# Offset and clip of the quantised tokens of groups 2 to 5 on GpSimd instead of VectorE

## The diff under test

The pass that subtracts the constant and clips (`quantised`) goes from VectorE to GpSimd for groups 2 to 5; groups 0 and 1 stay. It signals a new semaphore, `qb_late_ready`, for which TensorE's transposes of these groups and ScalarE's first copy of a projection now wait. GpSimd's queue gets the passes between its small root operations.

```diff
@@ GpSimd
-            for g in range(G):
+            def inverse_rms(g):
                 pool.wait_ge(sm["sq_done"], g + 1)
                 s_ = slice(g, g + 1)
                 pool.tensor_scalar(msq[:, s_], ssq[:, s_], 1.0 / DIN, 1e-6, ALU.mult, ALU.add).then_inc(sm["msq_ready"], 1)
                 pool.wait_ge(sm["msq_ready"], g + 1)
                 pool.tensor_tensor(rrms[:, s_], msq[:, s_], half_neg[0:R, 0:1], ALU.pow).then_inc(sm["rrms_ready"], 1)
 
-            pool.wait_ge(const_in, 16)
+            def quantised(g):
+
+                pool.wait_ge(sm["yround_ready"], g + 1)
+                if g >= NQB:
+                    pool.wait_ge(sm["qT_ps"], g - NQB + 1)
+                pool.tensor_scalar(qb[:, g % NQB], xp[0:R, g], ROUND, 127.0, ALU.subtract,
+                                   ALU.min).then_inc(sm["qb_late_ready"], 1)
...
+            for g in range(G - 1):
+                inverse_rms(g)
+            pool.wait_ge(const_in, 16)
+            quantised(2)
+            inverse_rms(G - 1)
+            quantised(3)
+            quantised(4)
             rstd_of(0, 0)
+            quantised(5)
             rstd_of(0, 1)
             for g in range(G - 1):
                 pool.wait_ge(sm["xhat_ready"], g + 1 if g + 2 < G else G)
@@ ScalarE, proj_read
-                        act.wait_ge(sm["qb_ready"], G)
+                        act.wait_ge(sm["qb_late_ready"], G - 2)
@@ VectorE
             quant_scales([3])
-            quantised(2)
             step("wscale", dve.tensor_scalar(small[:, 3:4], small[:, 1:2], 1.0 / 127.0, None, ALU.mult))
             absmax(4)
             absmax(5)
             quant_scales([4, 5])
             dve.tensor_scalar(dqs[:], amc[:], small[0:R, 3:4], None, ALU.mult).then_inc(sm["dqs_ready"], 1)
-            quantised(3)
             embed(0)
-            quantised(4)
             embed(1)
-            quantised(5)
             ln_apply(0, 0)
             embed(2)
             ln_apply(0, 1)
@@ TensorE, turn_q
-                pe.wait_ge(sm["qb_ready"], g + 1)
+                if g < 2:
+                    pe.wait_ge(sm["qb_ready"], g + 1)
+                else:
+                    pe.wait_ge(sm["qb_late_ready"], g - 1)
```

More of the change, by code:

```diff
@@ L238, in vit_block @@
         names = """pool_setup ident_ready bias_ps bias_sb wabs tot_ps wscale clip_t tern_pre tern_ready sq_done msq_ready rrms_ready
-            qpar dqs_ready amaxed yround_ready qb_ready qT_ps proj_ps h0_ready lnv_ready rstd_ready xhat_ready x1T_ps x1hi_ready
+            qpar dqs_ready amaxed yround_ready qb_ready qb_late_ready qT_ps proj_ps h0_ready lnv_ready rstd_ready xhat_ready x1T_ps x1hi_ready
             x1lo_ready x1_twice wqhi_ready wqlo_ready w2hi_ready w2lo_ready act_read rope_t proj1_ps qT2_sb
```

## The computation

```python
def _act_quant(x):
    scale = 127.0 / jnp.clip(jnp.max(jnp.abs(x), axis=-1, keepdims=True), Q_EPS, None)
    return jnp.clip(jnp.round(x * scale), -128.0, 127.0) / scale
...
patches = x.reshape(B, C, h, P, w, P).transpose(0, 2, 4, 3, 5, 1).reshape(B, h * w, P * P * C)
xn = _rms_norm(patches)
xq = xn + jax.lax.stop_gradient(_act_quant(xn) - xn)
wq = weight + jax.lax.stop_gradient(_weight_quant(weight) - weight)
proj = jnp.einsum('bnd,od->bno', xq, wq)
```

## The kernel as it stood

| | |
|---|---|
| time before, median of 3 runs | 248.05 us (246.63 to 249.02) |
| the profiled execution's own time | 244.69 us |
| its span in the profile | 242.9 us |
| PE (TensorE matmul) busy | 211.0 us (87%) |
| DVE (VectorE) busy | 166.2 us (68%) |
| ACT (ScalarE) busy | 97.5 us (40%) |
| POOL (GpSimd) busy | 76.3 us (31%) |

### Profiler output for the unedited kernel

One profiled execution on the slowest core, in us unless ns is written; L12 is line 12 of the kernel. 1 busy time (PEld: TensorE's weight loads), 2 busy tenths in 40 slices (PEclk: granted clock), 3 DMA queues, 4 the chain that ended last, 5 costly groups with the idle time before them and its releaser, 6 DMA issues.

```text
span 242.9 us, 5027 instructions
## 1 busy us (share of the span) xinstructions
PE 211.0 (87%) x2074; PEld 197.9 (81%) x2074; DVE 166.2 (68%) x272; ACT 97.5 (40%) x177; POOL 76.3 (31%) x74
## 2 busy tenths in 40 slices
PE   0155979999997999999599889999998999999995
PEld 0034769999884789999499889999887999999994
DVE  1779888663966787902246736717879869998882
ACT  3777859946772227653212612424250021100000
POOL 1141798000764344201325842625940000000000
PEclk9999999999999999999989999999999999999999
DMA  6997000000000020201589820400240002000003
GB/s 197 280 355 299 1 3 1 0 3 0 5 3 3 4 86 4 86 10 5 155 236 214 228 89 0 170 5 1 89 139 36 0 1 86 3 0 3 0 0 103
DMA packets 7116, 17.65 MB, mean 73 GB/s; under 512 B 2514, under 2 KB 3349, under 8 KB 6837
## 3 DMA queue, kind: packets, MB, share of 16 engines
q1 hardware_dynamic: 7093, 17.32, 23.8%
HBM read 16.65 MB, written 0.67 MB: 71 GB/s over the span
## 4 chain that ended last, share of the span: by engine, by line
PE 61%; DVE 22%; issue 5%; DMA 5%; SPq 3%; ACT 2%; POOL 1%; DVEq 0%; POOLq 0%
PE ps L257 15%; PE ps L259 14%; PE ps L258 14%; PE ps L1223 4%; DVE vT L1025 3%; PE ps L1380 3%; PE ps L1428 2%; DMA maskb<-mask_rows 2%; DVE rden L921 2%; SPq L390 2%; PE ps L1266 2%; DMA gate_rows<-gqry 2%; SPq L378 1%; DVE amax L769 1%; DVE stat L798 1%
## 5 line engine op out<-in xcount | busy, mean ns | idle before, releaser
L1060 DVE TENSOR_TENSOR gx<-maskb,oT 128x1184 fp32r<-128x1184 uint8 x32 | 45.1, 1429 | 5.6 <-PE ps L259 5.5
L1025 DVE COPY_PREDICATED vT<-maskb,ps 128x592 f32<-128x592 uint8 x28 | 23.2, 828 | 32.0 <-PE ps L259 23.1
L257 PE MATMUL ps<-x2hi,velo 128*128 128x296 f32 x128 | 40.5, 316 | 3.5 <-DVE vT L1025 3.5
L259 PE MATMUL ps<-x2hi,vehi 128*128 128x296 f32 x128 | 38.7, 302 | 0.0
L258 PE MATMUL ps<-x2lo,vehi 128*128 128x296 f32 x128 | 38.6, 302 | 0.0
L257 PE MATMUL ps<-gx,oelo 128*128 128x296 f32 x128 | 38.4, 300 | 0.0
L259 PE MATMUL ps<-gx,oehi 128*128 128x296 f32 x128 | 38.2, 299 | 0.0
L258 PE MATMUL ps<-gx,oehi 128*128 128x296 f32 x128 | 38.2, 298 | 0.0
L257 PEld LDWEIGHTS ps<-x2hi,velo 128*128 128x128 f32 x128 | 24.7, 193 | 4.2 <-DVE vT L1025 3.9
L258 PEld LDWEIGHTS ps<-x2lo,vehi 128*128 128x128 f32 x128 | 24.7, 193 | 0.0
L259 PEld LDWEIGHTS ps<-x2hi,vehi 128*128 128x128 f32 x128 | 24.6, 193 | 0.0
(11 more groups left out here) (148 smaller groups left out, 502.7 us busy)
## 6 DMA issues: line engine op xcount, KB each, us to landing
veraw<-value_w SPq DMA_DIRECT2D x8, 512.0 KB, 3.7
oeraw<-output_w SPq DMA_DIRECT2D x8, 512.0 KB, 3.6
maskb<-mask_rows SPq DMA_DIRECT2D x8, 296.0 KB, 8.0
xp<-x_rows SPq DMA_DIRECT2D x6, 336.0 KB, 8.4
wqraw<-w_qkv SPq DMA_DIRECT2D x1, 1280.0 KB, 12.3
w2raw<-w_qkgate SPq DMA_DIRECT2D x1, 1088.0 KB, 14.5
tw<-tok_weight SPq DMA_DIRECT2D x1, 768.0 KB, 7.1
out<-yo SPq DMA_DIRECT2D x4, 148.0 KB, 1.9
```

What stands on the lines that cost most here:

```text
L257: pe.matmul(o, llo, rhi, start=start, stop=False)
L259: return pe.matmul(o, lhi, rhi, start=False, stop=stop)
L1025: dve.copy_predicated(by_half(vT[:, c, 0:T]), by_half(maskb[:, c * NE + e]), ps[:, VB[n % 2]:VB[n % 2] + 2, 0:HALF]).then_inc(sm["sel_read ...
L1060: dve.tensor_tensor(gx[:, k % NGR].rearrange("p a b t -> p a (b t)"), bcast(maskb[:, k], 1, 2), oT[:, c].bitcast(F32), ALU.mult).then_inc( ...
```

## Timing with the edit

Slower: a run takes 3.3% more time than it did.

The kernel after took 253.99 us (median of 4 runs, 253.09 to 254.90), the kernel before 248.54 us in the same comparison: a ratio of 1.033, 95% interval 1.027 to 1.038. The change makes the kernel 3.3% slower. The ratio compares fast runs alone, in which the kernel before took about 245.9 us (253.99 / 1.033), while its median of 248.54 us holds slower runs too; by the two medians the difference is 5.45 us. The profiled execution after took 253.09 us with a span of 251.3 us, the one before 244.69 us with a span of 242.9 us.

What follows compares the result with a forecast made beforehand. The prediction took VectorE to bound the kernel from 16 to 37 us; 0.5 us lost to the later group 3 pass less 0.56 us saved on group 5 gave no change, 248.0 us, range 246.9 to 249.9 us.

Steps and rivals of the forecast that it cites:

- VectorE bounds the stage from 16 to 37 us: From 16 to 37 us VectorE never rests and carries the chain of waits almost unbroken; an earlier start at 37 ends earlier.
- little of the 2.2 us saved on VectorE is kept: Four passes leave VectorE's queue, about 2.2 us; savings ahead of 25.04 us become waiting for TensorE, leaving 0.56 us.
- a pass on GpSimd takes 1.4 us: Length of one moved 768-element pass on GpSimd, with one operand and no row for it: estimated 1.4 us.
- The two 'bounds': GpSimd pass lengths scaled to 768 elements: 1.0 us from a memset (time 247.5), 1.9 us from a two-operand subtraction (250.1).
- The sum: Whole kernel: plus 0.5 us for group 3's late pass, less 0.56 us for group 5's, is nothing: 248.0 us.
- loss of 0.5 us: Group 3's pass on GpSimd would end at 23.5 us, 0.5 us after the 22.98 where its transposes began before.
- gain of 0.56 us: On VectorE behind 25.04 us, only the pass of group 5 is saved, 0.56 us.
- group 5 is ready 2 us late: With 1.9 us passes, four queue on GpSimd with two powers between, delaying group 3's products too: 250.1 us; no separate chance.

## Looking back

### Why the prediction was wrong

The prediction was no change, 248.0 us with a range to 249.9 us; the kernel took 253.99 us, 3.3% more than before (interval 2.7% to 3.8%).

The main cause is the length of the moved pass on GpSimd: 2.78 us for 111 x 768 elements, where VectorE took 0.55 us, four times one behind the other on the path that ends last. The same kernel with passes of 1.50 us (half the columns, the other half left out, all waits and orders kept) took 1.003 times the time of before (interval 0.999 to 1.007); with passes of 2.14 us (subtraction alone) 1.021 times (1.013 to 1.029); with 2.78 us 1.033 times. One execution of each was traced. The rounding of group 2, ahead of all moved passes, starts within 0.23 us of the kernel before in these three traces; the tokens of group 5 were ready 1.19, 2.95 and 6.25 us later than before, and the last step of the stage started 1.27, 3.36 and 7.84 us later.

Point by point:

- That VectorE bounds the stage from 16 to 37 us, and that what ends later there ends later at the end, held in the main: the stage ended 7.84 us late by the traces, and the spans differ by 8.4 us. It doesn't hold to the letter: before the change the chain of waits was TensorE's for 2.03 us from 22.98, and again from 34.57 us on.
- That little of the 2.2 us saved on VectorE is kept, since TensorE waits for the same passes, held, and more: VectorE stood idle for 3.89 us ahead of its step for group 1, where it had waited 0.37 us.
- That a pass on GpSimd takes 1.4 us, between 1.0 and 1.9, is the step that failed. It was estimated from a memset (393 ns for 296 elements) and a subtraction of two tensors (1275 ns for 512), on the assumption that an operation with one tensor costs less than one with two. Measured with every other engine idle, the subtraction of two tensors takes 1.80 us for 768 elements, a scalar operation on one tensor 2.14 us, two scalar operations 2.78 us. The two 'bounds', taken from other forms of instruction, weren't bounds. The Trainium skill, GPSIMD Engine Reference, section 4.1 (Engine selection), says that an operation with one input runs roughly at line rate on this engine, that is, as fast as data can be fed to it. The trace does not agree for scalar operations: a plain copy of one tensor takes 0.82 us for 768 elements, about 1.1 ns each, the scalar operations 2.8 and 3.6 ns each, and here the measurement decides.
- The sum, redone for a short pass, gives the right time more than it gives the right terms. It had no change for 1.4 us, and with 1.50 us the kernel measured 0.3% more (interval 0.1% less to 0.7% more). But its loss of 0.5 us, up to the transposes of group 3, measured 1.18 us with 1.50 us passes (24.16 against 22.98), of which only about 0.2 us are the 0.1 us by which each of the two passes is longer than assumed. And its gain of 0.56 us, for the pass of group 5 taken off VectorE, didn't come: two normalisations there took 0.73 and 0.71 us instead of 0.41, and the stage ended 1.27 us late. That the whole time hardly moved is in part that 1.27 us is small against its spread.
- The rival "group 5 is ready 2 us late", at 250.1 us, had the right mechanism, four passes queueing on GpSimd with two powers between them, and priced it with a pass of 1.9 us. With 2.14 us group 5 was ready 2.95 us late, with 2.78 us 6.25 us late.
- Not foreseen was a second cost, on TensorE. It had waited 6.01, 3.23, 0.83 and 1.48 us for the four passes, and then its mean granted clock was 0.75 between 38 and 42 us and 0.91 between 42 and 50 us, so it was at 1.2 instead of 2.4 GHz for a part of them; with passes of 2.14 us, and waits of 5.37, 2.58, 0 and 0.77 us, it stayed at 1.00. Filling the waits with idle products brought 1.00 back, and shortened the path from the last pass to the end of the stage from 11.15 to 10.08 us (9.56 before the change); the time still was 1.030 times that of before (interval 1.022 to 1.038). So of the 7.84 us, 6.25 had been lost when the tokens of group 5 were ready, and about 1 us is this cost.

### What to carry to other kernels

Before work is moved to another engine, find a row for the same form of instruction there (opcode, number of operations, width); rows of other forms are no bounds, and where there is none, let the range reach well past the dearest neighbour: here the pass took 1.5 times the 1.9 us of the dearest one. Work that sits between two engines' hand-overs costs its new length once per step of the chain, so relieving the busiest engine is worth little where that engine then waits for the same result. If clipping has to go to GpSimd, count its scalar operations and columns: here 1.28 us less per pass, from 2.78 to 1.50 us, was the difference between 3.3% slower and no measurable loss. Moving fewer than four groups was not tried.

### What the runs showed of the hardware

- On GpSimd a scalar operation on one tensor is slower than a subtraction of two: 2.14 against 1.80 us for 111 x 768, and 2.78 us with a second scalar operation. A plain copy takes 0.82 us. The output type makes no difference in these (bf16 or float32 within 0.01 us).
- VectorE's normalisation of a group, 0.41 us before, took 1.35 us in the kernel after at 33.81 us, while GpSimd's 1.27 us subtraction ran from 33.74 to 35.01; it ended just behind it, at 35.16. With passes of 1.50 us, two normalisations took 0.73 and 0.71 us and ended at 28.21 and 30.10 us, 0.14 and 0.15 us behind a GpSimd operation (28.07 and 29.95). The Trainium skill, SBUF — State Buffer, section "SBUF: two separate sides", describes an exclusive lock between a GpSimd operation and a VectorE operation that uses the pair of ports the two engines share, and these rows agree with it. One row doesn't: a normalisation at 30.30 us in the kernel after took 1.02 us and ended at 31.32, while the pass beside it ran on to 33.13. None of this was tried by itself. In the kernel after the row of 1.35 us is not in the chain of waits; with passes of 1.50 us both rows are, and they took what the relief of VectorE should have given.
- TensorE's six products of a group took 1.49 us in one place and 0.82 us in another although the granted clock was 1.00 in both: in the kernel before at 23.51 and 29.09 us, in the kernel after at 34.10 and 38.06. With the waits filled, they took 0.82 us from 27.57 us on. So a granted clock of 1.00 in a row is no proof of the full pace.
